# Dense layers: finished banks copied out by ScalarE and added by a GpSimd DMA, and three of 32 wide one-hots on ScalarE

## The diff under test

A finished bank is copied by ScalarE to a new buffer of two slots, and GpSimd, idle before in these stretches, starts a DMA that adds the slot to the accumulators; each such DMA waits for the one before it. VectorE no longer adds. ScalarE makes a wide one-hot in quads 0, 2 and 5 of a lap, not in 0, 1, 4 and 5. The new buffer takes the place of a column of ones, which becomes a constant bias.

```diff
-        pair_one = take((1,))
+        flush_a = take((2, SPAN))
...
-        ACT_HOT, LATE = 2, 3
+        ACT_QUADS, LATE = (0, 2, 5), 3
...
+            def add_groups(l):
+                for n in range(2):
+                    pool.wait_ge(sums.ownc[n], (l + 1) * ((SPANS + 1 - n) // 2))
+
+                def step(s, k, u):
+                    v = load_span(s)
+                    pool.wait_ge(sums.acc, s + (TILES + l * PAIR_GROUPS + 1))
+                    wait(pool, sums.added, s * 16 + l * PAIR_GROUPS * 16)
+                    pool.dma_start(acc_t[0:H3, bass.ds(v * SPAN, SPAN)], flush_a[0:H3, k, :], accum_op=ALU.add).then_inc(sums.added, 16)
+                run_steps(pool, PAIR_GROUPS, 2, 0, step)
...
                 def step(s, k, u):
+                    if live(s, QUADS):
+                        pair(s, k, u)
+                    g, (kg, ug) = s - 7, back(k, u, 7, RING)
+                    if kg % QUADS_G == 0 and live(g, QUADS):
+                        n = kg // QUADS_G
+                        act.wait_ge(sums.mm, g + (GROUPS + l * QUADS + QUADS_G))
+                        wait(act, sums.added, ug * 32 + (n + l * PAIR_GROUPS - 1) * 16)
+                        act.activation(flush_a[0:H3, n, :], ps[0:H3, 4 + n, :], ACT.Copy).then_inc(sums.acc, 1)
...
-                    if k % 4 < ACT_HOT:
+                    if k in ACT_QUADS:
...
-                        act.activation(hot, hot, ACT.Relu, scale=-1.0, bias=pair_one).then_inc(sums.hot, 1)
+                        act.activation(hot, hot, ACT.Relu, scale=-1.0, bias=1.0).then_inc(sums.hot, 1)
...
-                run_steps(act, QUADS, RING, 0, step)
+                run_steps(act, QUADS, RING, 7, step)
...
-                        if kk % 4 < ACT_HOT:
+                        if kk in ACT_QUADS:
...
             def gin_pe(l):
                 g = gin
-                pe.wait_ge(sums.acc, TILES + (l + 1) * PAIR_GROUPS)
+                pe.wait_ge(sums.added, 16 * (l + 1) * PAIR_GROUPS)
...
-                    g, (kg, ug) = s - 8, back(k, u, 8, RING)
-                    flush = kg % QUADS_G == 0 and live(g, QUADS)
-                    if flush:
-                        group = ug * 2 + kg // QUADS_G
-                        v = load_span(group)
...
-                        for j in range(3 if kq % 4 < ACT_HOT else 4):
+                        for j in range(3 if kq in ACT_QUADS else 4):
...
-                    if flush:
-                        dve.wait_ge(sums.mm, g + (GROUPS + l * QUADS + QUADS_G))
-                        wait(dve, sums.acc, group + (TILES + l * PAIR_GROUPS))
-                        at = acc_t[0:H3, bass.ds(v * SPAN, SPAN)]
-                        dve.tensor_tensor(at, at, ps[0:H3, 4 + kg // QUADS_G, :], ALU.add).then_inc(sums.acc, 1)
-                run_steps(dve, QUADS, RING, 8, step)
+                run_steps(dve, QUADS, RING, 1, step)
```

More of the change, by code:

```diff
@@ L23 @@
 ONLY_PE = (mybir.EngineType.PE,)
+ONLY_POOL = (mybir.EngineType.Pool,)
 P = 128
@@ L76, in __init__ @@
         self.pst, self.oh, self.mm, self.acc = own["pst"], own["oh"], own["mm"], own["acc"]
+        self.added = sem("z_added")
         self.own, self.ownc = sem("z_own"), [sem("z_ownc0"), sem("z_ownc1")]
@@ L518, in gnn_program @@
         WIDE = [(c, h) for c in range(PCH) for h in range(4)]
-        s_init, s_const = sem("s_init"), sem("s_const")
-        TILE_NO, IDENT0, KEY_TAB, IDENT, BEFORE, ONES, FILL0, FILL1, FILL, EARLIER0, EARLIER = range(1, 12)
+        s_const = sem("s_const")
+        PADDED, TILE_NO, IDENT0, KEY_TAB, IDENT, BEFORE, ONES, FILL0, FILL1, FILL, EARLIER0, EARLIER = range(1, 13)
         s_srcin, s_dstin, s_keyin, s_win, s_fill = (sem(n) for n in ("s_srcin", "s_dstin", "s_keyin", "s_win", "s_fill"))
@@ L591, in hots_of_act @@
         def hots_of_act(l, k, u):
-            return u * (4 * ACT_HOT) + (l * (QUADS // 4) + k // 4) * (2 * ACT_HOT) + 2 * (k % 4) + 2
+            return u * (2 * len(ACT_QUADS)) + (l * (QUADS // RING) * (2 * len(ACT_QUADS)) + 2 * ACT_QUADS.index(k) + 2)
         def turn_bank(i):
@@ L728, in _ @@
         def _(sp):
-            sp.wait_ge(s_init, 1)
+            sp.wait_ge(s_const, PADDED)
             for view, arr, there in ((key_i[0], src, s_srcin), (key_i[1], dst, s_dstin), (wt, edge_weight, s_keyin)):
@@ L829, in _ @@
                 pool.memset(k[:, EC:COLS], NOKEY)
-            pool.memset(wt[:, EC:COLS], 0.0).then_inc(s_init, 1)
+            pool.memset(wt[:, EC:COLS], 0.0).then_inc(s_const, 1)
             pool.iota(iota[:, :], pattern=[[1, P]], base=0, channel_multiplier=0, allow_small_or_imprecise_dtypes=True)
@@ L916, in _, with load_span @@
                                         in_offset=bass.IndirectOffsetOnAxis(ap=tile_sel[:, b:b + 1], axis=0)).then_inc(pairs.got, 16)
+            def load_span(group):
+                _, v = nc.values_load_multi_w_load_instructions(
+                    span_row[0:1, bass.ds(group, 1)], ONLY_POOL, min_val=0, max_val=SPANS - 1,
+                    skip_runtime_bounds_check_because="each group of pairs belongs to one of the SPANS spans")
+                return v[0]
+            def add_groups(l):
[7 more added lines that the diff above has]
+                run_steps(pool, PAIR_GROUPS, 2, 0, step)
             for s in range(NSTEPS):
                 split(s, n0.pev, 0)
+            pool.wait_ge(pairs.lo, 64)
+            add_groups(0)
             for s in range(NSTEPS):
                 split(s, gin.zev, 1)
+            add_groups(1)
             for k in range(2):
@@ L1052, in step, with pair @@
                 def step(s, k, u):
+                    if live(s, QUADS):
[6 more added lines that the diff above has]
+                        act.activation(flush_a[0:H3, n, :], ps[0:H3, 4 + n, :], ACT.Copy).then_inc(sums.acc, 1)
+                def pair(s, k, u):
                     act.wait_ge(sums.smm, s + (l * QUADS + 1))
@@ L1058, in step @@
                         columns(s + 2, (k + 2) % RING)
-                    if k % 4 < ACT_HOT:
+                    if k in ACT_QUADS:
                         hot = pair_hot[:, k % 4, 3, :]
                         done = hots_of_act(l, k, u)
-                        if k % 4 == 0:
-                            act.wait_ge(sums.pst, columns_in(l, k, u))
+                        act.wait_ge(sums.pst, columns_in(l, k, u))
                         act.activation(hot, iota_s[:, :], ACT.Abs, scale=-1.0, bias=pair_at[:, k * 4 + 3:k * 4 + 4]).then_inc(sums.hot, 1)
                         act.wait_ge(sums.hot, done - 1)
-                        act.activation(hot, hot, ACT.Relu, scale=-1.0, bias=pair_one).then_inc(sums.hot, 1)
+                        act.activation(hot, hot, ACT.Relu, scale=-1.0, bias=1.0).then_inc(sums.hot, 1)
                 act.wait_ge(pairs.cells, 5)
@@ L2021, in _ @@
             ch.post(dve.memset(acc_t[0:H3, NP:SPANS * SPAN], 0.0))
-            ch.post(dve.tensor_copy(ident_h[:, :], ident[:, :]))
             for n in range(SPAN // P):
@@ L2029, in _ @@
             ch.sync()
-            dve.memset(pair_one, 1.0).then_inc(pairs.cells, 1)
+            dve.tensor_copy(ident_h[:, :], ident[:, :]).then_inc(pairs.cells, 1)
             dve.wait_ge(pairs.cells, 5)
@@ L2038, in own_columns @@
                     dve.wait_ge(sums.ownc[n], (l + 1) * ((SPANS + 1 - n) // 2))
[L2040 to L2044, removed]
             def pair_sums(l):
@@ L2061, in step @@
                         wait(dve, sums.mm, q + (GROUPS + l * QUADS - 3))
-                        for j in range(3 if kq % 4 < ACT_HOT else 4):
+                        for j in range(3 if kq in ACT_QUADS else 4):
                             ins = dve.tensor_scalar(pair_hot[:, kq % 4, j, :], iota_s[:, :], pair_at[:, kq * 4 + j:kq * 4 + j + 1], None, ALU.is_equal)
                         ins.then_inc(sums.oh, 1)
-                    if flush:
-                        dve.wait_ge(sums.mm, g + (GROUPS + l * QUADS + QUADS_G))
-                        wait(dve, sums.acc, group + (TILES + l * PAIR_GROUPS))
-                        at = acc_t[0:H3, bass.ds(v * SPAN, SPAN)]
-                        dve.tensor_tensor(at, at, ps[0:H3, 4 + kg // QUADS_G, :], ALU.add).then_inc(sums.acc, 1)
-                run_steps(dve, QUADS, RING, 8, step)
-                dve.wait_ge(sums.acc, TILES + (l + 1) * PAIR_GROUPS)
+                run_steps(dve, QUADS, RING, 1, step)
             def gin_dve(l):
```

## What the kernel has to compute

```python
def _gin_layer(x, src, dst, W1, b1, g1, be1, W2, b2, g2, be2):
    agg = jax.ops.segment_sum(x[src], dst, num_segments=x.shape[0])
    h = (x + agg) @ W1 + b1
    h = jnp.maximum(h, 0.0)
    h = _bn(h, g1, be1)
    h = h @ W2 + b2
    h = _bn(h, g2, be2)
    return jnp.where(h > 0, h, NEG_SLOPE * h)

x = _layernorm(x + L0(x, src, dst, edge_weight))
x = _layernorm(x + L1(x, src, dst))        # two _gin_layer calls, hidden width 32
x = _layernorm(x + L2(x, edge_index, edge_attr_128))
x = _layernorm(x + L3(x, edge_index_t))
```

## The kernel as it stood

| | |
|---|---|
| Time, median of 3 | 12914.93 us (12912.46 to 12979.05) |
| The profiled execution | 12907.97 us, span 12906.2 us |
| VectorE busy over the span | 9492.4 us (74%) |
| TensorE busy over the span | 7248.0 us (56%) |
| ScalarE busy over the span | 4307.8 us (33%) |
| GpSimd busy over the span | 6844.5 us (53%) |
| From 5200 to 6500 us (all of it quads): busy | TensorE 1175.94, VectorE 1245.74, ScalarE 1031.20, GpSimd 23.61 of 1300 us |
| The same stretch: granted TensorE clock, share of the DMA engines | 0.98, 0.37 |

### One profiled run, no edit

How to read it: one execution, slowest core, us unless ns; L and a number is a source line. 1 busy time by engine, 2 the same in 40 slices (tenths; PEclk the granted TensorE clock), 3 DMA queues, 4 the chain that set the end, 5 groups by cost and what they waited for, 6 DMA issues and landing times.

```text
span 12906.2 us, 238540 instructions
## 1 busy us (share of the span) xinstructions
PE 7248.0 (56%) x49340; PEld 5571.1 (43%) x49341; DVE 9492.4 (74%) x38243; ACT 4307.8 (33%) x12725; POOL 6844.5 (53%) x7116
## 2 busy tenths in 40 slices
PE   5000000144444458999989999688888854444442
PEld 5000000134333344444454444688888854444442
DVE  8767778255444459999989999788888876666656
ACT  1000000000000027888778887466666630000000
POOL 2777777777777750000000000377777747777774
PEclk5555555555555559999989999899999975555555
DMA  4545455843211223334333343455555543333333
GB/s 120 173 141 150 149 150 157 104 60 52 52 52 52 52 75 89 98 99 99 83 79 98 98 98 86 130 130 131 131 130 130 130 123 80 80 80 80 80 80 87
DMA packets 1553047, 1311.69 MB, mean 102 GB/s; under 512 B 420058, under 2 KB 1415933, under 8 KB 1552285
## 3 DMA queue, kind: packets, MB, share of 16 engines
q1 hardware_dynamic: 1095700, 715.85, 23.5%
q0 software_dynamic: 224352, 469.74, 14.4%
q10 hardware_dynamic: 232626, 122.48, 3.6%
HBM read 1133.89 MB, written 173.47 MB: 101 GB/s over the span
## 4 chain that ended last, share of the span: by engine, by line
POOL 26%; PE 13%; issue 12%; DVE 10%; DVEq 1%; DMA 1%; ACT 1%; SPq 0%; POOLq 0%; ACTq 0%
POOL work L903 26%; PE ps L1424 8%; DVE work L2063 6%; PE ps L1420 3%; DVE work L2057 1%; DVEq L2041 1%; DVE big L2069 0%; DMA x_tab<-work 0%; PE ps L1483 0%; DVEq L167 0%; DVE work L2000 0%; DVE work L1994 0%; PE ps L1503 0%; PE ps L1470 0%; DVE work L2122 0%
## 5 line engine op out<-in xcount | busy, mean ns | idle before, releaser
L903 POOL DMA_INDIRECT work<-q_tab,pay_a x1760 | 1675.9, 952 | 2251.8 <-DVE big L1809 1716.0
L1424 PE MATMUL ps<-work 128*96 128x512 bf16 x9024 | 2628.7, 383 | 0.0
L2063 DVE TENSOR_SCALAR work<-work 128x512 bf16<-128x512 f16 x7896 | 2482.1, 502 | 3.4 <-PE ps L1424 2.9
L1806 DVE TENSOR_TENSOR big<-big,ps 128x128 f32 (+1 forms) x5280 | 1500.5, 284 | 1312.5 <-PE ps L1294 911.5
L1420 PE MATMUL ps<-big,work 128*128 x9024 | 1877.3, 208 | 273.7 <-issue 165.1
L903 POOL DMA_INDIRECT work<-h_tab,pay_a x1760 | 1673.5, 951 | 671.5 <-issue 535.8
L870 POOL DMA_INDIRECT edges_a<-work,big x1660 | 1696.6, 1022 | 553.1 <-issue 503.8
L903 POOL DMA_INDIRECT work<-in_x_dram,pay_a x1760 | 1689.9, 960 | 545.1 <-issue 535.2
L1294 PE MATMUL ps<-work 128*128 128x128 f32 x3520 | 900.5, 437 | 1487.5 <-DMA work<-in_x_dram,pay_a 883.4
L1575 PE MATMUL ps<-work 128*128 128x129 f32 x3520 | 917.3, 442 | 1221.0 <-DVE work L1798 1217.3
L1294 PEld LDWEIGHTS ps<-work 128*128 128x128 f32 x3520 | 777.5, 325 | 1599.3 <-issue 1504.1
(11 more groups left out here) (376 smaller groups left out, 14803.3 us busy)
## 6 DMA issues: line engine op xcount, KB each, us to landing
work<-pair_lo SPq DMA_DIRECT2D x2256, 128.0 KB
work<-edges_a SPq DMA_DIRECT2D x440, 256.0 KB
work<-lo_rows SPq DMA_DIRECT2D x880, 128.0 KB
pay_a<-key_rows SPq DMA_DIRECT2D x166, 640.0 KB
work<-in_edge_attr_dram ACTq DMA_DIRECT2D x166, 640.0 KB
work<-in_x_dram,pay_a POOLq DMA_INDIRECT x1760
work<-q_tab,pay_a POOLq DMA_INDIRECT x1760
work<-h_tab,pay_a POOLq DMA_INDIRECT x1760
```

The lines of the kernel that those rows point to most:

```text
L903: pool.indirect_dma_start(out=ring[:, at:at + width], out_offset=None, in_=table, in_offset=bass.IndirectOffsetOnAxis(ap=pay[:, e, 1:2], a ...
L1424: m = pe.matmul(ps[0:H3, 4 + kk // QUADS_G, :], lhsT=pair_msg[:, kk % 4, j * H3:(j + 1) * H3], rhs=pair_hot[:, kk % 4, j, :], start=kk % Q ...
L1806: dve.tensor_tensor(o, o, tile_sums, ALU.add).then_inc(p.acc, 1)
L2063: ins = dve.tensor_scalar(pair_hot[:, kq % 4, j, :], iota_s[:, :], pair_at[:, kq * 4 + j:kq * 4 + j + 1], None, ALU.is_equal)
```

## Expected

VectorE was taken to bound the quads; relieved by 0.75 us a lap, it would leave TensorE the bound at 10.35 us, saving about 0.3 us over 282 laps, some 85 us. Predicted 12,825 us, range 12,690 to 13,060.

## On the chip

New time over old: 1.0229, so slower.

The changed kernel takes 13218.34 us (median; 13209.39 to 13221.05) against 12914.93 us before: ratio 1.0229, 95% interval 1.0214 to 1.0244 (from all runs of both kernels, not from the two medians). It is slower by 303 us, outside the predicted range. Nearly all of it lies in the two stretches of quads: from TensorE's first pick to its last sum of the dense layers the traces have 3405.5 us against 3127.8, so 278 us more. The clock isn't to blame: from 5200 to 6500 us the granted clock was 1.00, and 0.98 before.

What follows compares the result with a forecast made beforehand.

Steps and rivals of the forecast that it cites:

- VectorE bounds the quads: In the quads, VectorE was taken as the bound, TensorE close behind, at 10.64 us per lap of eight.
- sum of one-hots: VectorE's lap after the change: 37 wide one-hots x 0.267 us = 9.9 us, 0.75 us less than before.
- TensorE's own lap is 10.35 us, so 0.3 us are saved.: TensorE becomes the bound: seven quads at 1.25 us, one about 1.6 us; some 85 us saved over 282 laps.
- The chain of DMAs is the strongest way to slower.: Serial adding DMAs must finish within four quads' 5.2 us; at 6.0 us per bank, 1.36 us more a lap, near 13,300 us.
- ScalarE stays off the path.: ScalarE, idle 196.8 of 1,200 us, swaps two operations of about 0.7 us for two copies of about 0.6 us, without bounding.

## Looking back

### Why the prediction was wrong

The forecast was 12,825 us, faster; the change costs 303 us.

**The main cause** was in no step of the forecast, which took a DMA that nobody waits for to be free: the adding DMA slows the register loads with which TensorE's sequencer fetches the block numbers of each quad. They took 0.33 us before (one of 2,256 took 0.52 us); after, those that fall into the flight of the DMA take up to 1.19 us. TensorE doesn't hide them: where the load of a lap's last quad was slowed (to 0.93 us in the mean), that quad's first pick came 1.98 us after the one of the quad before in the median, and 1.38 us after it where the load was not slowed. Time and surplus of the loads (what TensorE's loads took above 0.332 us each, summed over the trace) go together in every kernel that kept the loads:

| | Loads' surplus, us | First pick to last sum, over the kernel before, us | Whole kernel over the kernel before, us |
|---|---|---|---|
| the change | 270.3 | 278 | 303 |
| the change, no DMA | 0 | -6 | -5 |
| the change, a quarter of the DMA's bytes | 53.7 | 64 | 87 |
| the change, block numbers in partition 127 | 307.7 | 316 | 340 |
| the kernel before, with such a DMA for nothing | 189.7 | 186 | 208 |

What removes the DMA alone removes the whole loss (12899.07 us, ratio 0.9997), and what adds the DMA alone to the kernel before brings two thirds of it (13112.21 us). The first two columns rest on one trace for each kernel, the last on medians. Between the layers, TensorE's pause from the last sum of one to the first of the next went from 114 to 124 us in the change, as it now waits for the last DMA; this and the surplus are together 280 us, where the stretch grew by 278 us. The other 25 us of the change lie outside the quads, which in its trace begin 19 us later (4924.8 against 4905.8 us), and 2 us earlier with the DMA left out. Why is not shown.

**"VectorE bounds the quads" and its sum of one-hots.** The sum held in size: 37 operations at 0.267 us were to take 9.9 us, and VectorE made a lap in 9.71 us where nothing stopped it. Before, it was indeed full: in the first layer its one-hots start 0.26 us apart, with 0.60 us for an add, and 36 and two of them make the lap of 10.64 us. But it wasn't VectorE alone that set the lap: with its adds gone and no DMA the kernel took the same time (12899.07 us), and VectorE was idle for 54.7 of 1,000 us before its wide one-hots.

**"TensorE's own lap is 10.35 us, so 0.3 us are saved."** This term was mis-sized, and it was the whole gain. The forecast took seven quads at 1.25 us and one of about 1.6 us at the loop's end. TensorE's quads before started at these times (first pick of each):

```profile
5605.89 0.21 PE L1420 MATMUL ps<-big,work 128*128 x1
...
5607.25 0.21 PE L1420 MATMUL ps<-big,work 128*128 x1
...
5608.92 0.21 PE L1420 MATMUL ps<-big,work 128*128 x1 [0.45 <-issue]
```

The step to the first quad of a bank takes 1.36 us, as TensorE then also waits on the bank's semaphore, and the one over the loop's end 1.67 us. Five quads of 1.25, two of 1.36 and one of 1.67 us make 10.64 us. Such a sum gives the measured lap whatever sets it, so by itself it doesn't show that TensorE was the one. What shows it is the changed kernel without its DMA: there VectorE has no adds and waits, yet TensorE's eight steps are in the median those of the kernel before, each to within 0.03 us. The forecast counted the 1.36 us as 1.25 and rounded the loop's end down, which is the 0.3 us. That the load of 0.33 us is in TensorE's lap shows in the run without DMA and loads, where VectorE's lap of 9.71 us came through between stalls.

**"The chain of DMAs is the strongest way to slower."** The forecast feared that each DMA, waiting for the one before, would not be through within four quads. The DMA was indeed what cost, but not so. It is issued in 0.8 us and lands 4.1 us after the start of its issue, within the estimate (issue of 1.25 us and 2.5 to 4 us more), which fits into the 5.8 us between two banks; GpSimd waited 12.6 of 1,200 us for it. That the price given for this case (1.36 us a lap, a kernel near 13,300 us) came near the measured 0.95 us and 13218.34 us is luck: the mechanism is another.

**"ScalarE stays off the path."** This held: its idle time before its copies of the picks grew from 196.8 to 312.6 us of 1,200 us.

**And the gain was out of reach in this form.** When TensorE's loads no longer hold VectorE back (the runs with the loads taken out of the loop), VectorE has no gaps, and GpSimd's turn in the chain waits for one: 14.05 us for a memset of one word, 10.5 us in the mean for 149 of 564 DMA issues. In the changed kernel, where TensorE keeps VectorE idle for 141.2 of 1,200 us, the issues take 0.8 us. The Trainium skill, page "SBUF — State Buffer", section "SBUF: two separate sides", says that VectorE in its 2-port modes and GpSimd share a port pair under an exclusive lock, held for a whole instruction, and that a DMA issued by GpSimd then starves at the writing of its descriptors. The traces agree that GpSimd is shut out: 10.5 us for issues, and 14.1 us in the mean for a plain memset. But it was shut out across all of VectorE's one-hots until the first gap, not for one of them, and whether these one-hots run in such a mode no run shows. The same section says that engine ports and DMA ports are disjoint, and that a DMA can't be slowed by a compute operation nor the other way round. A register load is not a compute operation; for it the measurement is the other way, 0.33 us against up to 1.19 us, and it decides.

### What to carry to other kernels

Before moving work off a busy engine, add up the sequencer of the next one quad by quad, with register loads, semaphore waits and the loop's end, not its busy time: here it was level with the engine that was relieved, and the lap stayed at 10.6 us. A DMA from SBUF to SBUF isn't free beside a loop that reads registers from SBUF; look at the longest, not the median, of the register loads. And don't put GpSimd into a chain beside a VectorE whose 16-bit one-hots leave no gaps.

### What the runs showed of the hardware

- A register load of TensorE's sequencer takes 0.33 us, and up to 1.19 us while packets of an adding SBUF-to-SBUF DMA are under way; 548 of 819 such loads were slow, 1 of 1,437 others. The queue that brings 128 KB from HBM for each quad doesn't do it (none above 521 ns before). Nor do GpSimd's gathers: in the later stages of the kernel before, 821 of TensorE's 880 loads fell on packets of that same queue, and none took over 350 ns:

```profile
L647 PEldq TENSOR_LOAD <-blk_a x880: 327/332/350, 8215.8 to 12772.1; - x176
```

- Moving the word to another partition didn't help: from partition 127 the loads took up to 1.44 us. Only 0 and 127 were tried. Whether the DMA's reads of SBUF or its adding are to blame wasn't tried either.
- A GpSimd memset of one word took 14.05 us beside VectorE's 128x512 one-hots in bf16 made without a gap, and ended 0.04 us after the last of them.
- The length of a VectorE record isn't its cost. In the first layer of the trace before, the one-hots last 348 ns at 4,900 us and some 780 ns from 5,800 us on, 716 ns in the mean from 5200 to 6400 us, while VectorE never stops; they start 0.26 us apart all the time. In the second layer (here 6800 to 8000 us) they last 347 ns, near the median of every other trace (345 to 351 ns):

```profile
L2063 DVE TENSOR_SCALAR work<-work 128x512 bf16<-128x512 f16 x3138 | 900.4, 347 | 0.2
```

What lets the record's length grow stays open.
